# A gated cross-attention and FFN kernel: doubled queries ahead of the scales, bias work moved up, values spread copy by copy, last output in two DMAs

## What was changed

The SP queue issues both halves of slot 0's doubled queries before the two DMAs of scales, where the second half came behind them. GpSimd takes the two bias subtractions ahead of its wait for the scales, and scales w2 of the first two blocks inside the first pair, in front of the first two LayerNorm factors. ScalarE moves the matching bias work, the dequantisation of the second layers, and the centring of w1 to other places, and VectorE adds the LoRA part one unit later. Slot 0's values of the next pair are spread one copy at a time in blocks e = 3 and 4 of the FFN, where all four copies stood at the end of the pair. The second linear layer waits for each half of its high input by itself. The last output goes out in two DMAs.

```diff
--- before.py
+++ after.py
@@ -215,9 +215,13 @@
                         load_ctx(p + 1, s)
                     for s in range(SLOTS):
                         spread_queries(p + 1, s)
-                for s in range(SLOTS):
+                for s in range(SLOTS if more else 1):
                     sp.wait_ge(o_ev, 2 * SLOTS * p + 2 * (s + 1))
                     sp.dma_start(out_v[SLOTS * p + s], zn[:, s]).then_inc(zn_moved, 16)
+                for d in range(0 if more else 2):
+                    tiles = slice(T // 2 * d, T // 2 * (d + 1))
+                    sp.wait_ge(o_ev, 2 * SLOTS * p + d + 3)
+                    sp.dma_start(out_v[SLOTS * p + 1][:, tiles], zn[:, 1, tiles]).then_inc(zn_moved, 16)
 
             def load_tables(half, side):
                 tiles, sides = slice(2 * half, 2 * half + 2), slice(2 * side, 2 * side + 2)
@@ -233,20 +237,19 @@
             load_ctx(0, 1)
             sp.dma_start(q_int[:, :, :], q_d).then_inc(q_in, 16)
             sp.wait_ge(two_zero, 1)
-            spread_half(0, 0, 0)
+            spread_queries(0, 0)
 
             groups = P // GROUP
             for k in range(NF):
                 sp.dma_start(w_scale[:, k, :],
                              scale_d[k * groups:(k + 1) * groups].unsqueeze(1).broadcast_to([groups, GROUP, LAYERS * D])
                              ).then_inc(scale_in[k], 16)
-            spread_half(0, 0, 1)
             spread_queries(0, 1)
             for p in range(PAIRS - 1):
                 pair(p, True)
             pair(PAIRS - 1, False)
 
-            sp.wait_ge(zn_moved, 16 * SLOTS * PAIRS)
+            sp.wait_ge(zn_moved, 16 * (SLOTS * PAIRS + 1))
 
 
         @block.gpsimd
@@ -303,6 +306,8 @@
 
             def pair(p, more):
                 for d in range(2):
+                    if p == 0:
+                        scale_w2(d)
                     inverse_std(p, ln_event(0, 0, d))
                 if p == 0:
                     scale_w2(BLOCKS - 1)
@@ -373,13 +378,12 @@
             pool.wait_ge(gate_tanh, 1)
             for s in range(SLOTS):
                 gate_rows(0, s)
+            for b in range(BLOCKS - 1):
+                bias_less_row(b)
             for k in range(NF):
                 pool.wait_ge(scale_in[k], 16)
             for b in range(BLOCKS):
                 scale_weight(2 * b, w1_scaled)
-            for b in range(BLOCKS - 1):
-                bias_less_row(b)
-                scale_w2(b)
             for p in range(PAIRS - 1):
                 pair(p, True)
             pair(PAIRS - 1, False)
@@ -417,13 +421,13 @@
                 act.activation(outT[:, u % 2], bank[4 + u % 2][:, 0:NF * P].rearrange("p (f n) -> p f n", f=NF),
                                ACT.Copy).then_inc(out_ev, 1)
 
-            def spread_values(p, s, halves=range(2)):
+            def spread_values(p, s, halves=range(2), chunks=range(NC)):
 
                 act.wait_ge(ctx_in[s], 16 * (p + 1))
                 for a in halves:
                     keys = slice(a * C, (a + 1) * C)
                     dst = v_pair[keys, s].rearrange("p (t c) h a e -> p t c h a e", c=NC)
-                    for c in range(NC):
+                    for c in chunks:
                         rows = slice(c * C, (c + 1) * C)
                         act.activation(dst[:, :, c, :, a, :],
                                        ctx[rows, s].rearrange("p t (h a e) -> p t h a e", a=2, e=HD)[:, :, :, a, :],
@@ -501,11 +505,17 @@
                         e = SLOTS * blk + s
                         gelu(p, blk, s)
                         if blk + s < BLOCKS:
+                            if more and e == 4:
+                                spread_values(p + 1, 0, range(0, 1), range(1, 2))
                             scale_y1(p, blk + s, 1 - s, 0)
+                            if more and e == 4:
+                                spread_values(p + 1, 0, range(1, 2), range(0, 1))
 
                             if more and e in (2, 3):
                                 centre_queries(p + 1, 1, 2 * (e - 2))
                             scale_y1(p, blk + s, 1 - s, 1)
+                            if more and e in (3, 4):
+                                spread_values(p + 1, 0, range(e - 3, e - 2), range(e - 3, e - 2))
                             if more and e == 0:
                                 centre_queries(p + 1, 0, 2)
                             if p == 0 and e == 0:
@@ -516,14 +526,17 @@
                                 evacuate_qk(p + 1, 2 * (e - 1) + j, bank[4 + 2 * s + j])
                 for u in range(T, UNITS) if more else []:
                     evacuate_qk(p + 1, u, bank[4 + u % 2])
-                if more:
-                    spread_values(p + 1, 0)
 
             def bias_part(j):
 
                 act.activation(bias_h[:, :, :], bias_f, ACT.Copy).then_inc(bias_rounded, 1)
                 act.wait_ge(bias_rounded, j + 1)
                 act.activation(bias_rows[32 * j:32 * j + 1], bias_h[32 * j:32 * j + 1], ACT.Copy).then_inc(bias_set, 1)
+
+            def less_rounded_bias(j):
+
+                act.wait_ge(bias_rest, j)
+                bias_part(j)
 
             def evacuate_lora(turn):
 
@@ -550,11 +563,13 @@
 
             def prepare_beside_first(u):
 
-                if u in (2, 4):
-                    act.wait_ge(bias_rest, u // 2)
-                    bias_part(u // 2)
-                if u in (3, 5):
-                    centre_w1((u - 3) // 2)
+                if u == 0:
+                    for l in (1, 3, 5):
+                        dequantise(l)
+                if u == 1:
+                    less_rounded_bias(2)
+                if u in (4, 6):
+                    centre_w1((u - 4) // 2)
                 if u in (4, 5, 6):
                     split_w2(u - 4)
 
@@ -575,10 +590,11 @@
                     spread_values(0, 0)
                 if u in (2, T + 1):
                     evacuate_lora(u // T)
-                if u in (T, UNITS - 2):
+                if u == T:
                     act.wait_ge(q_in, 16)
-                    for l in (0, 2, 4) if u == T else (1, 3, 5):
+                    for l in (0, 2, 4):
                         dequantise(l)
+            less_rounded_bias(1)
             act.wait_ge(vec_in, 16)
             for p in range(PAIRS - 1):
                 pair(p, True)
@@ -728,8 +744,8 @@
                         evacuate_state(p, (u + 1) // T, NC * ((u + 1) % T))
                     if u >= 1:
                         x1_statistics(p, u - 1)
-                    if p == 0 and 1 <= u < UNITS - 1:
-                        add_lora((u - 1) // NF, (u - 1) % NF)
+                    if p == 0 and u >= 2:
+                        add_lora((u - 2) // NF, (u - 2) % NF)
                 residual_x1(p, UNITS - 1)
                 x1_statistics(p, UNITS - 1)
                 evacuate_h1(p, 0)
@@ -988,10 +1004,10 @@
                 n = (BLOCKS * p + blk) * SLOTS + s
                 if p == 0 and s == 0:
                     pe.wait_ge(w2_rest, blk + 1)
-                pe.wait_ge(u_gelu, 2 * NF * n + NF)
-
                 for f in range(NF):
                     for i, (w, k) in enumerate((w, k) for k in range(NF) for w in (w2_hi, w2_lo)):
+                        if f == 0 and i % 2 == 0:
+                            pe.wait_ge(u_gelu, 2 * NF * n + k + 1)
                         pe.matmul(bank[2 * s + f][:, :], w[:, blk, k, f * P:(f + 1) * P], u_hi[:, k, :],
                                   start=(i == 0), stop=False)
                 for f in range(NF):
```

## The program it belongs to

```python
def retention_forward(Q, K, V):
    q = _xpos(split(Q, HEAD), downscale=False)
    k = _xpos(split(K, HEAD), downscale=True)
    v = split(V, HEAD)
    D = _decay_mask(S, _gammas(HEADS).astype(Q.dtype))
    scores = jnp.einsum('bhsd,bhtd->bhst', q, k) * D[None]
    out = jnp.einsum('bhst,bhtd->bhsd', scores, v)
    return out.transpose(0, 2, 1, 3).reshape(B, S, HEADS * HEAD)

def _dequant(q, scale):
    w = q.astype(jnp.float32) / 7.5 - 1.0
    return w * jnp.repeat(scale, GROUP, axis=1)

def _qlora_linear(x, q, scale, bias, la, lb):
    w = _dequant(q, scale)
    base = jnp.einsum('btd,od->bto', x, w) + bias
    lora = jnp.einsum('btr,or->bto', jnp.einsum('btd,rd->btr', x, la), lb)
    return base + lora

def _L0_ffn_ref(x, qweights, scales, biases, lora_a, lora_b, ln_gamma, ln_beta):
    h = x
    for blk in range(3):
        i0, i1 = (2 * blk, 2 * blk + 1)
        y = _qlora_linear(h, qweights[i0], scales[i0], biases[i0], lora_a[i0], lora_b[i0])
        y = _layernorm(y, ln_gamma[blk], ln_beta[blk])
        y = jax.nn.gelu(y, approximate=False)
        y = _qlora_linear(y, qweights[i1], scales[i1], biases[i1], lora_a[i1], lora_b[i1])
        h = y + h
    return h

x = x + jnp.tanh(g_xattn[0]) * _L0_xattn_ref(_layernorm(x, axis=-1), ctx_1024, ctx_1024)
x = x + jnp.tanh(g_ffn[0]) * _L0_ffn_ref(_layernorm(x, axis=-1), ...)
```

## Where the time went without the edit

| | before |
|---|---|
| time, median of 3 runs | 373.17 us (370.05 to 373.97) |
| the profiled execution's own time | 373.68 us |
| its span in the profile | 371.8 us |
| mean granted TensorE clock | 0.979 |
| busy: PE / DVE / ACT / POOL | 92% / 67% / 61% / 51% |
| PE's share of the chain that ended last | 64% |

### Profiler output for the unedited kernel

How to read it: one execution, slowest core, us unless ns; L and a number is a source line. 1 busy time by engine, 2 the same in 40 slices (tenths; PEclk the granted TensorE clock), 3 DMA queues, 4 the chain that set the end, 5 groups by cost and what they waited for, 6 DMA issues and landing times.

```text
span 371.8 us, 9347 instructions
## 1 busy us (share of the span) xinstructions
PE 341.6 (92%) x3784; PEld 277.1 (75%) x3784; DVE 249.8 (67%) x665; ACT 225.0 (61%) x456; POOL 190.8 (51%) x292
## 2 busy tenths in 40 slices
PE   0788799999999999999999999999999999999994
PEld 0566678777778788778878787778878788878772
DVE  3795389765557677766667687756666786565664
ACT  3896137667677723567877624667868523665560
POOL 4220847797968312687968113787879012412210
PEclk9998689999999999999999999999999999999999
DMA  7976103300110413300110503300100500000003
GB/s 231 380 205 133 38 2 116 116 0 2 28 28 3 134 40 115 115 2 0 30 29 0 171 5 116 115 0 8 38 14 16 157 4 4 0 3 0 0 2 113
DMA packets 20073, 23.36 MB, mean 63 GB/s; under 512 B 1853, under 2 KB 18365, under 8 KB 19902
## 3 DMA queue, kind: packets, MB, share of 16 engines
q1 hardware_dynamic: 19296, 22.03, 19.4%
q10 hardware_dynamic: 734, 0.74, 0.8%
HBM read 14.37 MB, written 4.19 MB: 50 GB/s over the span
## 4 chain that ended last, share of the span: by engine, by line
PE 64%; DVE 12%; ACT 9%; DMA 6%; POOL 3%; issue 2%; SPq 1%; DVEq 0%; ACTq 0%; POOLq 0%
PE bank L995 9%; PE bank L956 8%; PE bank L964 8%; PE bank L853 7%; PE bank L909 5%; PE bank L892 5%; PE bank L1001 5%; PE bank L874 4%; PE bank L982 4%; DMA q_two<-qT 4%; DVE st L633 3%; DMA tab<-in_tables 3%; PE bank L919 3%; ACT v_pair L428 3%; PE bank L955 2%; ACT k_head L451 2%
## 5 line engine op out<-in xcount | busy, mean ns | idle before, releaser
L296 POOL TENSOR_TENSOR ve<-mv,eps 128x2 f32<-128x2 f32 x64 | 12.7, 198 | 112.0 <-DVE mv L639 111.6
L633 DVE BATCH_NORM_STATS2 st<-bank 128x6 f32<-128x256 f32 x96 | 36.3, 420 | 42.0 <-PE bank L964 42.0
L408 ACT ACTIVATE zn<-bank,rs 128x256 f32<-128x256 f32 x96 | 40.5, 478 | 31.8 <-POOL rs L298 31.5
L956 PE MATMUL bank<-w,h 128*128 128x256 f32 x192 | 56.5, 380 | 0.0
L662 DVE TENSOR_TENSOR sT<-bank,const 128x512 f32<-128x512 f32 x64 | 43.1, 684 | 18.1 <-PE bank L853 17.8
L964 PE MATMUL bank<-w,h 128*128 128x256 f32 x192 | 54.5, 379 | 0.0
L417 ACT ACTIVATE u_exact<-bank 128x256 f32<-128x256 f32 x32 | 12.2, 383 | 61.6 <-PE bank L909 61.6
L298 POOL TENSOR_TENSOR rs<-ve,minus_half 128x2 f32<-128x2 f32 x64 | 44.9, 702 | 5.0
L439 ACT ACTIVATE u_hi<-bank,vec 128x512 fp32r<-128x512 f32 x48 | 35.0, 789 | 13.2 <-PE bank L982 13.2
L853 PE MATMUL bank<-q_two,k_head 64*128 64x128 f32 x512 | 39.6, 297 | 3.1 <-DMA q_two<-qT 3.1
L995 PE MATMUL bank<-u_hi,w_hi 128*128 128x512 f32 x96 | 41.8, 436 | 0.5 <-ACT u_hi L439 0.5
(11 more groups left out here) (87 smaller groups left out, 676.9 us busy)
## 6 DMA issues: line engine op xcount, KB each, us to landing
x<-in_x SPq DMA_DIRECT2D x8, 512.0 KB, 3.5
ctx<-in_ctx SPq DMA_DIRECT2D x8, 512.0 KB, 4.5
q_two<-qT SPq DMA_DIRECT2D x64, 64.0 KB, 2.0
out<-zn SPq DMA_DIRECT2D x8, 512.0 KB, 4.0
tab<-in_tables SPq DMA_DIRECT2D x4, 512.0 KB, 10.5
q_int<-in_qweights SPq DMA_DIRECT2D x1, 1536.0 KB, 14.6
shared<-in_scales SPq DMA_DIRECT2D x2, 768.0 KB
zn<-in_bias ACTq DMA_DIRECT2D x1, 195.0 KB
```

What stands on the lines that cost most here:

```text
L408: act.activation(zn[:, s, 2 * d + i, :], bank[2 * s + d][:, i * D:(i + 1) * D], ACT.Identity, scale=rs[:, s, d, i:i + 1]).then_inc(zn_read ...
L633: dve.bn_stats(st[:, s, d, i, :], src(s, d, i)).then_inc(ln_st, 1)
L956: pe.matmul(out, hT[s][:, 0, t * P:(t + 1) * P], w1[:, blk, 0, :], start=False, stop=False, skip_group_check=True)
```

## A guess before measuring

The prediction took TensorE, 92% busy, to bound the kernel, so its idle and slow-clock times count. Gains of 6.1 (start), 1.5 (boundaries) and 0.8 (last output) sum to 8.4 us: 373.2 becomes 364.8 us, range 361.0 to 370.0.

## On the chip

Run time went down by 0.53%.

| | before | changed kernel |
|---|---|---|
| time, median of 10 executions each | 372.5 us (370.05 to 373.97) | 369.47 us (368.69 to 370.37) |
| ratio to before | | 0.9947, 95% interval 0.9921 to 0.9973 |
| the profiled execution's own time | 373.68 us | 368.90 us |
| its span | 371.8 us | 367.0 us |
| its mean granted clock | 0.979 | 0.989 |

The kernel became faster by 0.3 to 0.8%, where 2.3% were forecast. A ratio in this document leaves out the executions more than 1.5% above the fastest of their kernel (18 of the 44 of the kernel before that were timed for the experiments), so it can differ from the quotient of the medians; here it lies nearer 1.

The account below looks back on a forecast made before the run.

Parts of the forecast that it names:

- the first term of the sum: Start, doubled queries ahead of the scales: at most 8.1 us from wait and clock, less 2 us, so 6.1 us gain.
- The 3.12 us wait: Start: TensorE stands until the doubled queries of slot 0's second half land; issuing them ahead of the scales removes this.
- the 5.0 us for the clock: Start, behind the wait for queries: the clock stays up, regaining 3.4 and 1.6 us lost at 0.50 and 0.73.
- 2 us are given back: Start: later scales delay GpSimd's first-layer scaling perhaps 2 to 4 us and the row behind it, costing 2 us of gain.
- The strongest way to end slower: First attention: late scaled w1 holds up VectorE's add_lora, TensorE idles, the clock falls: 375 us; chance of slower 0.04.
- The boundaries: Three pair boundaries: TensorE's 1.9 us wait for the values' four copies, spread over late blocks, gives 1.5 us.
- The tail: End of the kernel: half the bytes may save 0.8 us of the last output's 2.5 us wait.
- The finer wait of the second layer: In linear2: gives nearly nothing, since TensorE then waits for u_lo instead.

Follow-up runs that it names:

- the work of the start alone: The kernel before with only the bias subtractions, dequantisation, scaling of w2 and add_lora moved as in the change; 370.17 us, ratio 0.9975.

## Afterwards

### Why the prediction was wrong

It forecast 364.8 us, 8.4 less than the 373.2 us of before; measured were 369.47 us beside 372.5 us, a ratio of 0.9947 (0.9921 to 0.9973). The direction was right by luck, for a smaller reason than the forecast's main one: the part that was to carry the gain, 6.1 of the 8.4 us, gave nothing. The size was about four times too large by the ratio (2.0 us) and almost three times by the medians (3.0 us).

**The main cause.** Doubled queries ahead of the scales are worth nothing here: the step that failed is the first term of the sum, 3.1 us of wait and 5.0 us of low clock, less 2 us given back. With the order put back in the changed kernel it took 368.69 us, against 369.47 us with it; the order alone, put into the kernel before, made it 375.02 us where it had 372.88 (ratio 1.0113, interval 1.0053 to 1.0174). The wait for the queries does go, but scales issued 6 us later let GpSimd begin at 43.6 us and not at 38.2. Behind the scales stand the first layers' weights, the second layers' and the LayerNorm factors, on one engine. The scales are issued late mostly since the queue that issues both works in order and stood 3.8 us until ScalarE had written the second half's queries; from 24 to 26 us the DMA engines moved 38 GB/s instead of 133. No run gave the scales a queue of their own, so what the order would be worth without this wait stays open. The measured gain comes from the rest of the change: with all but the order in place the ratio to before was 0.9929 (0.9888 to 0.9970).

**The 3.12 us wait went; the 5.0 us for the clock did not come.** The forecast took the low clock of one profile for something the wait caused and its removal would give back. The 5.0 us for the low clock were taken from one execution at a mean clock of 0.979. Of 44 executions of the same kernel the mean clock ranged from 0.971 to 0.997 and the time from 375.35 to 367.55 us; in a second profile the wait was 1.51 us and the clock low for 20 us. Nor did the length of the low clock follow the idle time before it: after the same 2.10 us of waiting for keys it was low for 7 us in the changed kernel, for 3 us with the order undone, and not at all with the work of the start alone. A time before of 373 us is an average over executions with and without such stretches, and the changed kernel has one of its own: 0.50 from 32 to 38 us, 3.4 us lost with its edges, where the profile of before lost 1.7 us from 28 to 34 us. The forecast's single window of 7.2 us ahead of the wait, at 0.97, hid this earlier fall. Over all executions the mean clock rose from 0.9825 to 0.9903, and none of ten fell under 0.984, where 26 of 44 had. Among the 44 an execution is 0.26 us shorter for each 0.001 of mean clock, so this rise goes with 2.0 of the 2.9 us between the means. At an equal clock the whole change is worth 0.9 us: 370.3 against 369.4 for the executions between 0.987 and 0.9945.

**"2 us are given back" was mis-sized.** The forecast named the mechanism, scales 2 to 4 us late on GpSimd's row, and they were 5.4 us late. What came back was all of the gain. The forecast let the scales land 2 to 4 us late for 7 us of later issue; they were issued 6.0 us later and used 5.4 us later. Three more places in the start cost time. The bias subtraction, moved ahead, runs beside VectorE's key addition, which takes 1.90 us instead of 0.42; TensorE stands 2.10 us, and in this execution the clock falls behind that. With the subtraction held until the keys were made the addition took 0.43 us, but the kernel 369.01 us, since TensorE then waited 1.08 us for slot 1's queries (now the ones behind the scales) and 1.73 us for normalised rows. With two blocks' second layers left unscaled as well, which cuts GpSimd's row by 2.8 us, it took 367.88 us, and TensorE waited 2.59 us for slot 1's queries; at an equal clock that is no gain. And add_lora, one unit later, now ends in the last unit, in front of the statistics: the lead of the profiled execution fell from 4.7 us at the first linear layer to 3.55 us at the first transposes of normalised y.

**The strongest way to end slower was real.** It said that late scales would hold up VectorE's add_lora, that TensorE would idle and the clock fall again: 375 us. The order alone did just this, at 375.02 us, with 2.26 us of VectorE in add_lora. The rest of the change, 5.5 us in the medians, spares the changed kernel from it; 1.1 to 1.6 us of this are the boundaries and the tail, and the rest, by subtraction, is the moved start work, bias work and add_lora above all, which the forecast took for small. Which of its moves does it was not run apart. Its chance of slower, 0.04, was read from the whole change; the order by itself deserved to be priced against the moves that pay for it.

**The boundaries: 1.5 us forecast, about 0.5 measured.** TensorE's first state matmul waited for VectorE, just behind the wait for the values. The two waits together were 1.9 + 0.5 us and are now 1.9 us: 0.2 us a boundary in the profile. **The tail: 0.8 us forecast, 0.7 measured.** The last landing's wait fell from 2.5 to 1.9 us, and the profiled execution, 4.1 us ahead at its last output (364.08 against 368.17 us), was 4.8 us ahead at the end. These two parts without the rest were worth 1.1 to 1.6 us at an equal clock, so they, and not the order, are the best supported part of the gain, though their ratio by itself reaches 1 (0.9955, interval 0.9902 to 1.0007). **The finer wait of the second layer** gave nearly nothing, as forecast: at the end TensorE waited for u_lo instead (0.31 and 0.41 us).

**What stays open.** Why the mean clock rose is argued more than shown. The kernel with the moved start work alone had no wait for ScalarE's keys (1.59 us in the second profile of before, none in the first) and a mean clock under 0.984 in 2 executions of 12; but the kernel with spread values and two output DMAs, whose start is that of before, had a mean clock of 0.9865 beside 0.9825, in ten executions. Part of that difference may be chance, and a few times ten executions can't say how much.

### What to carry to other kernels

A DMA that moves ahead of another moves the other back: before counting a removed wait, find what the delayed bytes feed, and walk down the engine behind them (here 5.4 us late scales, a whole row of GpSimd work). On a queue that works in order it also puts that other DMA behind its own wait for data: here 3.8 us with the DMA engines nearly idle. A stretch of low clock in one profile is a sample; price it by the mean clocks of many executions, not by that stretch. And where a wait is taken away, look at which semaphore comes next at the same instruction or the one behind it: 0.6 us of waiting for values was worth 0.2.

### What the runs showed of the hardware

- VectorE's addition of two arrays in SBUF (256 columns, from 28.00 us) took 1.90 us while GpSimd subtracted two arrays in SBUF (27.98 to 29.61 us), and 0.42 or 0.43 us without it. The Trainium skill, "SBUF — State Buffer", section "SBUF: two separate sides", says that these two engines share a pair of ports as an exclusive lock, held for the whole instruction; the trace agrees: the addition ended 0.3 us after the subtraction.
- The granted clock of TensorE fell to 0.50 behind single idle times from 0.6 us (in the thin work from 26 to 28 us) to 3.4 us, and stayed at 1.00 behind 1.04 us in one execution. Behind the same 2.10 us it was low for 7 us in the changed kernel, for some 3 us with the order undone, and not at all with the work of the start alone. So no single idle time of these profiles tells the low stretch behind it. The Trainium skill, "TensorE: Matmul & The Clock Gate", section "Part 1: The HAM clock gate", names two levels, 1.2 and 2.4 GHz; the windows agree, with 0.50 and 1.00 wherever the clock didn't change inside one. The same section says that one kernel's count of matmuls at the lower level, behind its start, varied from run to run; here the mean clock of one unchanged kernel varied from 0.971 to 0.997.
- Two per cent of time (367.55 against 375.35 us) lie between executions of one unchanged kernel with a short thin stretch at its start. That is more than the effect of this change.
